# Graph 1: chunks summed in fours, the sort weighed anew, and one TensorE signal per four chunks

### Which function is being tuned?

```python
alpha = jax.nn.leaky_relu(a_src[src] + a_dst[dst], NEG_SLOPE)
amax = jax.ops.segment_max(alpha, dst, num_segments=N)
...
ex = jnp.exp(alpha - amax[dst])
denom = jax.ops.segment_sum(ex, dst, num_segments=N)
attn = ex / (denom[dst] + 1e-16)
msg = h[src] * attn[:, :, None]
out = jax.ops.segment_sum(msg, dst, num_segments=N)
```

### What does the change do?

Chunks come in fours of one tile instead of in pairs: the first 680 chunks (`FOURS`) have one PSUM group, one signal and one addition per four chunks, the last 152 have one each, which makes 322 additions. GpSimd waits ahead of every fourth gather in the first part. VectorE and TensorE load two register values per group of eight there, not four. The chunk layout (`fours_rest`) follows. The costs of the sort's steps are changed (2000 to 1880, 400 to 475), and slots behind chunk 680 get seven tenths of the share of the others. The diff, without the lines that only rename `even`, `odd` and `even_odd`:

```diff
@@ -87,12 +87,12 @@
         J1, K1, NC1 = g1.J, g1.K, g1.NCH
         J2, K2, NC2, W2 = g2.J, g2.K, g2.NCH, g2.W
         NG1 = NC1 // CG
-        PAIRED = (NC1 - T + 1) // CG * CG
-        NSUM1 = PAIRED // 2 + NC1 - PAIRED
+        FOURS = (NC1 - 3 * T) // CG * CG
+        NSUM1 = FOURS // 4 + NC1 - FOURS
 
         def sums_in(c):
 
-            return c // 2 if c <= PAIRED else PAIRED // 2 + c - PAIRED
+            return c // 4 if c <= FOURS else FOURS // 4 + c - FOURS
 
         SECT = [41, 42] + list(range(45, NC2 // W2, 3)) + [NC2 // W2]
         NSEC = len(SECT) - 1
@@ -380,7 +380,7 @@
             for w in range(2):
                 yield 1500, [("row", w)]
             for b in range(T + 1):
-                yield 2000, ([("pmask", b)] if b < T else []) + ([("pick", b - 1)] if b else [])
+                yield 1880, ([("pmask", b)] if b < T else []) + ([("pick", b - 1)] if b else [])
             for n in range(7):
                 yield 4500, [("fields", n)]
             for n in range(9):
@@ -392,7 +392,7 @@
                     ops += [("turn", j // 16)] if j % 16 == 0 else [("hot", j // 4)] if j % 4 == 2 else []
                 if 6 <= j < 2 * HB + 6:
                     ops.append(("onehots", j - 6))
-                yield 400, ops
+                yield 475, ops
                 if j == HB + 7:
                     for n in range(4):
                         yield 3000, [("decode", 0, n)]
@@ -405,9 +405,16 @@
             due.append(spent)
             spent += cost
         FILL1 = (NG1 - 5) * CG
+        WEIGHT1 = FOURS + (FILL1 - FOURS) * 7 // 10
+
+        def slot_for(t):
+
+            w = t * WEIGHT1 // spent
+            return min(w if w <= FOURS else FOURS + (w - FOURS) * 10 // 7, FILL1)
+
         sort_slots = [[] for _ in range(FILL1 + 1)]
         for step, t in zip(sort_steps, due):
-            sort_slots[min(t * FILL1 // spent, FILL1)].extend(step)
+            sort_slots[slot_for(t)].extend(step)
 
 
         MAP1, UNS = 18, 36
@@ -773,8 +780,11 @@
                     g_true_peaks(g, g1, 2, 1)
                 for k in range(CG):
                     c = i * CG + k
-                    if i >= 3 and k % 2 == 0:
-                        g.wait_ge(p_sum, sums_in((i - 3) * CG + k + 2))
+                    old = (i - 3) * CG + k
+                    if i >= 3 and k % 4 == 0 and old < FOURS:
+                        g.wait_ge(p_sum, sums_in(old + 4))
+                    if i >= 3 and k % 2 == 0 and old >= FOURS:
+                        g.wait_ge(p_sum, sums_in(old + 2))
                     g.indirect_dma_start(out=G1[i % 3][:, k, :], out_offset=None, in_=g1.table,
                                          in_offset=bass.IndirectOffsetOnAxis(ap=g1.idx[:, c:c + 1], axis=0)).then_inc(l_g[i % 3], 16)
 
@@ -1338,7 +1348,7 @@
                             pe.wait_ge(a_w32, i - 1)
 
                         m = sums_in(c)
-                        first, last = c % 2 == 0 or c >= PAIRED, c % 2 == 1 or c >= PAIRED
+                        first, last = c % 4 == 0 or c >= FOURS, c % 4 == 3 or c >= FOURS
                         if first and m >= 3:
                             pe.wait_ge(v_add, m - 2)
                         t = pe.matmul(sbank[m % 3][:, 0:g1.R], S1[:, i % 2, k, :], G1[(i - 2) % 3][:, k, :], start=first, stop=last)
@@ -1349,8 +1359,8 @@
                             pe.wait_ge(s_tab, 1)
                             pe.wait_ge(s_map1, 4)
                         o = K1 * 128 + i * CG
-                        if i * CG < PAIRED:
-                            pe.load(regs[0:CG // 2], g1.tm[0:1, o + 1:o + CG:2])
+                        if i * CG < FOURS:
+                            pe.load(regs[0:2], g1.tm[0:1, o + 3:o + CG:4])
                         else:
                             pe.load(regs, g1.tm[0:1, o:o + CG])
                         pe.wait_ge(v_oT, i + 1)
@@ -1358,7 +1368,7 @@
                             pe.wait_ge(v_z, 4 * (i - 1) + 1)
                         for n in range(CG):
                             t = pe.matmul(pbank[1][:, n * 48:n * 48 + 48], ST1[:, i % 2, n, :],
-                                          tab31s[:, bass.ds(pe.snap(regs[n // 2 if i * CG < PAIRED else n], min_val=0, max_val=T * 16), 16), :], start=True, stop=True)
+                                          tab31s[:, bass.ds(pe.snap(regs[n // 4 if i * CG < FOURS else n], min_val=0, max_val=T * 16), 16), :], start=True, stop=True)
                         t.then_inc(p_ad, 1)
                     for op in sort_at(i * CG + k):
                         p_sort(pe, op)
@@ -1444,7 +1454,7 @@
 
         def vector_program(v):
             c = Tick(s_v)
-            even, odd = junk[:, 0:T], junk[:, T:2 * T]
+            whole4, rest4 = junk[:, 0:T], junk[:, T:2 * T]
 
             def block_of(out, in_, add):
 
@@ -1459,17 +1469,17 @@
                 v.tensor_tensor_scan(cum, ones[:, 0:T], n, 0.0, ALU.mult, ALU.add).then_inc(*c.one())
                 v.wait_ge(*c.now())
 
-            def even_odd():
+            def fours_rest():
 
                 v.tensor_copy(nchi[:, :], nch[:, :]).then_inc(*c.one())
                 v.wait_ge(*c.now())
-                v.tensor_scalar(nchi[:, :], nchi[:, :], 2046, None, ALU.bitwise_and).then_inc(*c.one())
-                v.wait_ge(*c.now())
-                v.tensor_copy(even, nchi[:, :]).then_inc(*c.one())
-                v.wait_ge(*c.now())
-                v.tensor_tensor(odd, nch[:, :], even, ALU.subtract).then_inc(*c.one())
-                prefix(thr[:, 0:T], even)
-                prefix(thr[:, T:2 * T], odd)
+                v.tensor_scalar(nchi[:, :], nchi[:, :], 2044, None, ALU.bitwise_and).then_inc(*c.one())
+                v.wait_ge(*c.now())
+                v.tensor_copy(whole4, nchi[:, :]).then_inc(*c.one())
+                v.wait_ge(*c.now())
+                v.tensor_tensor(rest4, nch[:, :], whole4, ALU.subtract).then_inc(*c.one())
+                prefix(thr[:, 0:T], whole4)
+                prefix(thr[:, T:2 * T], rest4)
 
             def from_end():
 
@@ -1479,13 +1489,13 @@
             def padded_chunks():
 
                 block_of(nch[:, :], tot[:, :], 127)
-                even_odd()
-                v.tensor_tensor(off[:, :], thr[:, 0:T], even, ALU.subtract).then_inc(*c.one())
-                v.tensor_tensor(dd[:, :], odd, thr[:, T:2 * T], ALU.subtract).then_inc(*c.one())
+                fours_rest()
+                v.tensor_tensor(off[:, :], thr[:, 0:T], whole4, ALU.subtract).then_inc(*c.one())
+                v.tensor_scalar(dd[:, :], thr[:, T:2 * T], -1.0, None, ALU.mult).then_inc(*c.one())
                 v.tensor_scalar(nch[:, :], thr[:, 0:T], 128.0, None, ALU.mult).then_inc(*c.one())
                 v.wait_ge(*c.now())
                 v.tensor_scalar(off[:, :], off[:, :], 128.0, -1.0, ALU.mult, ALU.add).then_inc(*c.one())
-                v.tensor_scalar(dd[:, :], dd[:, :], 128.0, 128.0 * (NC1 - 1), ALU.mult, ALU.add).then_inc(*c.one())
+                v.tensor_scalar(dd[:, :], dd[:, :], 128.0, 128.0 * NC1, ALU.mult, ALU.add).then_inc(*c.one())
                 v.wait_ge(*c.now())
                 v.tensor_tensor(off[:, :], off[:, :], pre[:, :], ALU.add).then_inc(*c.one())
                 v.tensor_tensor(dd[:, :], dd[:, :], nch[:, :], ALU.subtract).then_inc(*c.one())
@@ -1629,14 +1639,14 @@
 
             def add(n):
 
-                if n < PAIRED // 2:
-                    i, k = divmod(n, CG // 2)
-                    rg, o = CG // 2 * (i % 2), 2 * n
+                if n < FOURS // 4:
+                    i, k = divmod(n, 2)
+                    rg, o = 2 * (i % 2), 4 * n
                     if k == 0:
-                        v.load(regs[rg:rg + CG // 2], g1.tm[0:1, o + 1:o + CG:2])
+                        v.load(regs[rg:rg + 2], g1.tm[0:1, o + 3:o + CG:4])
                 else:
-                    rg, k = 0, (n - PAIRED // 2) % CG
-                    o = PAIRED + n - PAIRED // 2
+                    rg, k = 0, (n - FOURS // 4) % CG
+                    o = FOURS + n - FOURS // 4
                     if k == 0:
                         v.load(regs, g1.tm[0:1, o:o + CG])
                 if n == 0:
@@ -1689,7 +1699,7 @@
             for i in range(NG1 + 2):
                 for k in range(CG):
                     n = (i - 2) * CG + k
-                    if n >= PAIRED or (k % 2 == 1 and n >= 3):
+                    if n >= FOURS or (k % 4 == 3 and n >= 7):
                         add(sums_in(n) - 1)
                     if 1 <= i <= NG1:
                         if k == 0:
@@ -1955,9 +1965,9 @@
                 v.scalar_tensor_tensor(nch[:, :], nch[:, :], 1.0, off[:, :], ALU.add, ALU.mult).then_inc(*c.one())
                 v.wait_ge(*c.now())
             if step == 6:
-                even_odd()
-                v.tensor_tensor(dd[:, :], dd[:, :], even, ALU.add).then_inc(*c.one())
-                v.scalar_tensor_tensor(lastblk, lastblk, -float(NC1 - 1), odd, ALU.add, ALU.subtract).then_inc(*c.one())
```

(9 more changed lines are left out.)

### What did one profiled run look like?

One profiled execution on the slowest core, in us unless ns is written; L12 is line 12 of the kernel. 1 busy time (PEld: TensorE's weight loads), 2 busy tenths in 40 slices (PEclk: granted clock), 3 DMA queues, 4 the chain that ended last, 5 costly groups with the idle time before them and its releaser, 6 DMA issues.

```text
span 2789.9 us, 38890 instructions
## 1 busy us (share of the span) xinstructions
PE 2177.4 (78%) x10736; PEld 1362.3 (49%) x10820; DVE 1908.6 (68%) x5345; ACT 821.2 (29%) x2023; POOL 1606.4 (58%) x1778
## 2 busy tenths in 40 slices
PE   5666777688888898899777757887888788788736
PEld 3433444455555455555444634445455455555425
DVE  6577988798899898899868823444444444555467
ACT  3321111132233232323126522333233233333313
POOL 1356667666666666667646454566656566666500
PEclk9888997799999899999877768898988899999878
DMA  6233444443334443344460012222222222222248
GB/s 189 94 108 108 113 111 116 113 110 102 103 109 113 103 111 102 103 113 111 106 185 4 7 26 57 50 63 72 51 59 60 61 57 60 65 59 61 56 173 310
DMA packets 159493, 263.20 MB, mean 94 GB/s; under 512 B 42246, under 2 KB 81988, under 8 KB 159268
## 3 DMA queue, kind: packets, MB, share of 16 engines
q0 software_dynamic: 61376, 124.22, 19.4%
q1 hardware_dynamic: 97892, 136.33, 15.0%
HBM read 219.59 MB, written 40.84 MB: 93 GB/s over the span
## 4 chain that ended last, share of the span: by engine, by line
PE 44%; DVE 18%; another core or an unknown queue 14%; issue 13%; ACT 3%; DVEq 3%; POOL 1%; DMA 1%; SPq 1%; ACTq 1%
PE pb L1344 10%; PE pb L1256 8%; PE pb L1242 8%; PE pb L1227 5%; PE pb L1360 2%; PE pb L1219 2%; DVE x_sb L2369 2%; PE pb L1228 1%; DVE big L1648 1%; DVEq L2507 1%; DVE x_sb L1921 1%; PE pb L1330 1%; DVE acc L2513 1%; PE pb L1134 1%
## 5 line engine op out<-in xcount | busy, mean ns | idle before, releaser
L778 POOL DMA_INDIRECT Gb<-table,idx x560 | 581.1, 1038 | 342.7 <-issue 135.3
L1242 PE MATMUL pb<-big,Gb 128*128 128x512 f32 (+1 forms) x832 | 448.8, 654 | 77.7 <-ACT early L867 42.4
L1256 PE MATMUL pb<-Gb,early 128*128 128x256 f32 x1568 | 426.3, 417 | 91.0 <-issue 57.2
L1344 PE MATMUL pb<-Gb,Sall 128*128 128x264 f32 x1120 | 388.3, 447 | 40.2 <-DVE big L1648 28.4
L2369 DVE TENSOR_SCALAR x_sb<-iota,x_sb 128x610 bf16<-128x610 f16 x1024 | 408.2, 443 | 1.7 <-PE pb L1228 1.7
L1256 PEld LDWEIGHTS pb<-Gb,early 128*128 128x128 f32 x1568 | 304.8, 205 | 193.6 <-issue 113.9
L2441 DVE TENSOR_TENSOR idx<-pb,b2B 128x256 f32<-128x256 f32 x196 | 82.8, 423 | 446.1 <-remote 351.8
L778 POOL DMA_INDIRECT early<-table,idx x272 | 279.6, 1028 | 140.1 <-issue 66.1
L1227 PE MATMUL pb<-x_sb 128*128 128x512 bf16 x940 | 330.3, 389 | 2.8 <-DVE x_sb L2369 2.0
L867 ACT ACTIVATE early<-pb,b1c 128x512 f32<-128x512 f32 (+1 forms) x208 | 136.8, 661 | 625.2 <-remote 406.5
L712 POOL DMA_INDIRECT dl<-table,idx x224 | 214.4, 957 | 160.7 <-issue 80.7
(11 more groups left out here) (461 smaller groups left out, 3392.6 us busy)
## 6 DMA issues: line engine op xcount, KB each, us to landing
Sall<-dlT SPq DMA_DIRECT2D x186, 256.0 KB
Y<-idx SPq DMA_DIRECT2D x96, 256.0 KB
big<-Y SPq DMA_DIRECT2D x16, 1024.0 KB, 11.4
x_sb<-in_x_dram SPq DMA_DIRECT2D x8, 1536.0 KB, 20.8
Gb<-table,idx POOLq DMA_INDIRECT x560
early<-table,idx POOLq DMA_INDIRECT x480
out_dram<-x_sb SPq DMA_DIRECT2D x24, 256.0 KB
Gb<-in_L_ffn_W_dram SPq DMA_DIRECT2D x8, 512.0 KB
```

Source lines behind the costliest of these rows:

```text
L778: g.indirect_dma_start(out=G1[i % 3][:, k, :], out_offset=None, in_=g1.table, in_offset=bass.IndirectOffsetOnAxis(ap=g1.idx[:, c:c + 1], a ...
L1242: t = pe.matmul(pbank[b][:, 0:nt * 128], W1s[:, w, k, f * 128:f * 128 + 128], xT[:, t0:t0 + nt, k * 128:k * 128 + 128], start=k == 0, stop ...
L1256: t = pe.matmul(pbank[b][:, 0:D], hh[:, bi % 2, f, j * 128:j * 128 + 128], W2s[:, w, f, :], start=f == 0, stop=f == 3)
L1344: t = pe.matmul(sbank[m % 3][:, 0:g1.R], S1[:, i % 2, k, :], G1[(i - 2) % 3][:, k, :], start=first, stop=last)
```

### How long did it take before?

| | us |
|---|---|
| median of 3 runs | 2803.91 |
| lowest and highest | 2778.62, 2803.98 |
| the profiled execution's own time | 2791.71 |
| its span | 2789.9 |
| busy PE, DVE, POOL, ACT in it | 2177.4, 1908.6, 1606.4, 821.2 |

### What was predicted before the run?

VectorE and TensorE were taken to share the limit in graph 1's edge part. About half of VectorE's 50 us saved plus a little for bank waits, some 30 us, gave 2773 us, range 2738 to 2808.

### Did it help?

New time over old: 1.0109, so slower.

| | before | changed |
|---|---|---|
| median, us | 2804.08 (2778.62 to 2827.32, 10 runs) | 2827.85 (2815.42 to 2845.79, 10 runs) |
| ratio to before, 95% interval | | 1.0109 (1.0069 to 1.0150) |
| the profiled execution's own time / its span | 2791.71 / 2789.9 | 2825.22 / 2823.4 |

The changed kernel is slower by 1.1%: 24 us between the medians, some 30 us by the ratio. The forecast was 2773 us, in a range of 2738 to 2808.

The account below looks back on a forecast made before the run.

Parts of the forecast that it names:

- follows and does not lead: Edge part of graph 1: GpSimd, busy 64 to 67 us of 100, waits for TensorE's sums and does not set the pace.
- its coarser wait is free: GpSimd's wait ahead of every fourth gather: holds a gather back by up to two more chunks, but there is room.
- 144 us of waiting to spare: GpSimd's waits for TensorE's sums in the kernel before, 101.6 and 42.7 us, taken as room for the coarser wait.
- 118 additions fewer are 50 us less for VectorE: Edge part of graph 1: additions fall from 440 to 322, at 428 ns each, so VectorE loses 50 us of work.
- Half of those 50 us: Part of VectorE's saved additions expected to shorten the time, about half of 50 us, as TensorE is above 80% busy.
- a little of the waits for the banks: TensorE's waits for the additions, 39.2 and 7.9 us: a little gained, as a bank is turned over half as often.
- Shares of 89 to 92%: VectorE's busy time per 100 us in graph 1's edge part, read as a limit shared with TensorE at 83 to 88.
- The new spread of the sort counts as zero: New sort weights push early sort steps closer together and spread the placements; claimed effect zero.
- The strongest way to the other side: Rival: packed sort steps, single chunks and GpSimd's late start give about 2815 us; slower by over 1% had chance 0.06.
- the packed early steps: Part of the 2815 us rival: early sort steps, packed closer, slow their stretch; no size of its own.
- the single chunks: Part of the 2815 us rival: 152 chunks with an addition each slow their stretch; no size of its own.
- GpSimd's late start: Part of the 2815 us rival: GpSimd, released only every fourth gather, starts late; no size of its own.

### Why was the prediction wrong?

The main cause of the slowdown is GpSimd's coarser wait, one ahead of every fourth gather for four chunks at once. Put alone into the kernel before, which keeps its pairs, its signals and its sort, it made it slower by 1.4% (ratio 1.0143, 1.0091 to 1.0196). The whole change measured 1.0109 at first and 1.0115 (1.0076 to 1.0154) on the same chip as that run. With the sums in fours and the sort spread anew but GpSimd waiting ahead of every second gather again, and TensorE signalling every second chunk, the kernel took 1.0025 of the time before (0.9997 to 1.0053), on a chip on which the changed kernel did not run; with only the signals put back and the coarse wait kept, it took 1.0109 on the chip of the 1.0143 and the 1.0115. In what follows, groups are groups of eight chunks, and "the copy" is ScalarE's: for the sort TensorE makes a row of one-hots in one PSUM bank, ScalarE copies it out, and TensorE's next such matmul waits for that.

Point by point:

- **GpSimd "follows and does not lead", and its coarser wait is free because it has 144 us of waiting to spare.** This step failed: it put at nothing what measured 1.4% of the kernel, some 40 us. The gathers did not come too late: they still landed a median of 7.6 us ahead of their use (9.3 before). But GpSimd's wait also sets when gathers start and how many are issued in a row, and with it TensorE stood idle longer. From group 8 to group 98 its idle time rose from 187.8 to 217.7 us, and what it waited for the copy, each stretch counted once, from 25.5 to 69.2 us. That wait is 17 to 26 us in the three kernels with a wait per two gathers and 56 to 78 us in the five profiles with one per four. With the coarse wait alone put into the kernel before, these groups took 38.2 us longer in the trace, and the wait for the copy rose by 38.4 us, from 25.5 to 63.9 us.
- **118 additions fewer are 50 us less for VectorE.** Right for the additions: they went from 187.0 to 136.2 us. VectorE in all has 37.9 us less, since its other work took 12.9 us longer, 5.9 us of that in the sort's one-hots.
- **Half of those 50 us, and a little of the waits for the banks, some 30 us, shorten the span.** Wrong. With the coarse wait taken back the fours stood at 1.0025, so at best 0.03% faster by the interval, and not the 1.1% forecast. On one chip the pairs and the fours, both with the new spread and a wait per two gathers, took 2759.64 and 2761.10 us, though VectorE had 39.6 us less to do in the fours: from group 8 to group 98 its idle time rose by 38.9 us, from 120.5 to 159.4 us. Shares of 89 to 92% had been read as a limit, but 39.6 us of VectorE's work less did not move the pace. What sets it, no run isolated. In the changed kernel TensorE waited less for the additions before summing, 20.6 and 17.0 us and not 39.2 and 7.9, which is 9.5 us less in all.
- **The new spread of the sort counts as zero.** Right with a wait per two gathers: put alone into the kernel before, it measured 0.9995 (0.9968 to 1.0022). With the coarse wait it may matter: the fours with the old spread measured 1.0245 on one chip, the changed kernel 1.0109 and 1.0115 on others. That difference was not measured on one chip.
- **The strongest way to the other side, 2815 us,** named three causes, the packed early steps, the single chunks and GpSimd's late start. The sign came from the third, though gathers that land late were not how. The new spread alone is cleared; the single chunks went with the fours, the new spread and the wait per two gathers in the kernel that measured 1.0025 (0.9997 to 1.0053), so together they cost at most 0.5%.

The Trainium skill, page "TensorE: Matmul & The Clock Gate", section "The cost: per-tile semaphore tail", prices a semaphore increment of packed matmuls at 26.3 ns and so speaks for fewer of them. An estimate by that figure for the 118 signals saved is 3.1 us, 0.1%. No run here shows it: with a signal per two chunks and the coarse wait the ratio was 1.0109, with one per four 1.0115, and both intervals are wider than 0.1%.

How the coarser wait costs TensorE its time is read from traces, not isolated. A gather takes about 1 us and starts 1.25 to 1.3 us after the last one when nothing holds it, and late in an unbroken run of them signals of TensorE arrive late (last section). One wait per four lets four gathers go together, 5 us, and then GpSimd stands until four more chunks are summed and signalled. In the changed kernel seven groups in a row have one hold-up each, of 2.8 to 5.0 us, the first ending at 579 us and the last at 662 us, and TensorE idles for the last 2.3 to 2.9 us of it; such a group takes 13.8 us, against 12.7 on the average of all. Hold-ups as such are no more frequent with the coarse wait: from group 8 to group 98 there are 114 of over 2 us before and 88 in the changed kernel. The long ones are: of over 4 us there are 20 to 23 in the three kernels with a wait per two gathers and 27 to 34 in the five profiles with one per four. These counts do not order the kernels by their cost. The coarse wait also does two things at once, as it lets four gathers go together and starts the first two of them later; no run parts these. So the way from the wait to TensorE's idle time stays open.

### What carries over to other kernels?

A wait is also a pacing device: before making one coarser, look at what the engine will do in one go once it is let through, and who needs signals meanwhile. If two engines that wait for each other are both over 80% busy, a saving on one of them may come back whole as idle time, as 39.6 us did here; take nothing for it until a trace shows that the other one waits for it. When several things change together, put the smallest one alone into the old kernel first: here one wait, put in alone, cost as much as the whole change.

### What did the runs show of the hardware?

TensorE's signals arrive late while GpSimd issues indirect gathers without a break. For the 1,024 placement matmuls the trace gives the start of each and the records of their signal. The table counts those with a record between 0.15 and 0.5 us behind the start, by what GpSimd did at the start (an unbroken run: gathers less than 1.45 us apart). Some 11 to 14% of these signals have no record, which lowers the shares; in the first row at most 5 to 7% can be missing, so it does not lower them alike.

| GpSimd at the matmul's start | before: matmuls, prompt | changed: matmuls, prompt |
|---|---|---|
| no gather begun for over 1.9 us | 61, 93% | 80, 95% |
| first gather of a run | 329, 60% | 264, 67% |
| second | 301, 65% | 241, 56% |
| third | 136, 21% | 189, 38% |
| fourth | 183, 31% | 166, 40% |
| fifth or later | 14, 0% | 84, 7% |

The late ones come in bursts. In one place of the changed kernel, at 592.5 us, there were five in 0.24 us behind 4.4 us without one, and TensorE, VectorE and ScalarE all stood still for the last 2 us of these. A burst starts a median of 1.9 us (before) and 2.0 us (changed) after the start of the last gather. It is TensorE's signals that are late: in the changed kernel, from 300 to 1390 us, all 302 records of ScalarE's signals and 99.5% of the 1,419 of VectorE's stand within 0.1 us of the end of an instruction that gives them. Both kernels show the late signals, so they do not come with the change; the change has more matmuls in its worst row, 84 and not 14. The rows depend on where a run is said to break: with 1.6 us and not 1.45 us, the fifth or later are 50 (18% prompt) and 136 (7%), and the later rows stay the lower ones. That the gathers hold up the signals is inferred from the two going together; no run took the gathers away.
